# Graph layers with the centred rows in PSUM and fewer waits on TensorE

### Which function is being tuned?

```python
def layer(h, params):
    W, b, g, beta = params
    h = h * norm_out
    agg = jax.ops.segment_sum(h[src], dst, num_segments=n)
    agg = agg * norm_in
    out = agg @ W + b
    out = _layer_norm(out, g, beta)
    out = jax.nn.gelu(out, approximate=False)
    return (out, None)
h, _ = jax.lax.scan(layer, features, (Ws, bs, ln_g, ln_b))
return _layernorm(x + h, axis=-1)
```

### What does the change do?

The centred rows go to two PSUM banks, `ps_z` (used in the setup only) and the fifth bank of `ps_a`; they are scaled in place there, and GELU reads them there. The wait of the products for a free `ps_y` bank moves from TensorE to GpSimd's subtraction, so TensorE waits once per node tile, for the low half. In the edge part TensorE no longer waits for the copy and the first column of five tiles earlier; the wait for the selection stays, and the vector engine makes that selection after it. The vector engine also waits at the end of the setup for the DMA that clears the row buffer.

```diff
+        ps_t = [ps_z[:, :], ps_f[4]]
...
             def low(j, c, k):
 
+                pool.wait_ge(t_ok, done(j - 1))
                 pool.wait_ge(hi_ok, done(j + 1))
                 pool.sem_inc(tick, 1)
                 g.tensor_tensor(s_lo[:, k, :, :], agg_t[:, :, bass.ds(c * P, P)], s_hi[:, k, :, :].bitcast(f32),
...
             link(v.tensor_tensor(q0[:, :], scan_q, sum_q, ALU.subtract))
+            dve.wait_ge(h_clear, 16)
             v.engine_nop().then_inc(setup_ok, 1)
...
-                v.scalar_tensor_tensor(rows[:, k, :], ps_y[k][:, :], mv[:, k, 0:1], gam,
+                v.scalar_tensor_tensor(ps_t[k], ps_y[k][:, :], mv[:, k, 0:1], gam,
                                        ALU.subtract, ALU.mult).then_inc(t_ok, 1)
...
-                v.scalar_tensor_tensor(rows[:, k, :], rows[:, k, :], rstd[:, k:k + 1], bet[:, :],
+                v.scalar_tensor_tensor(ps_t[k], ps_t[k], rstd[:, k:k + 1], bet[:, :],
                                        ALU.mult, ALU.add).then_inc(u_ok, 1)
...
-                a.activation(rows[:, 2 + k, :], rows[:, k, :], ACT.Gelu).then_inc(h_ok, 1)
+                a.activation(rows[:, 2 + k, :], ps_t[k], ACT.Gelu).then_inc(h_ok, 1)
...
                         pe.wait_ge(sel_ok, i + L * 2 + k + 1)
                         pe.sem_inc(pe_tick, 1)
-                        pe.wait_ge(ev_ok, done(i + k - GS + 1))
-                        pe.wait_ge(edge_ok, done(i + k - GS + 1))
-                        pe.sem_inc(pe_tick, 1)
                         for b in range(KB):
...
-                        pe.wait_ge(t_ok, done(j + k - 1))
+                        pe.wait_ge(lo_ok, done(j + k + 1))
                         pe.sem_inc(pe_tick, 1)
                         mm(ps_y[k][:, :], ones2[:, :], b_rows[:, :], start=True, stop=False)
-                        pe.wait_ge(hi_ok, done(j + k + 1))
-                        pe.sem_inc(pe_tick, 1)
                         for b in range(KB):
                             mm(ps_y[k][:, :], s_hi[:, k, b, :], w_hi[:, b, :], start=False, stop=False)
                             mm(ps_y[k][:, :], s_hi[:, k, b, :], w_lo[:, b, :], start=False, stop=False)
-                        pe.wait_ge(lo_ok, done(j + k + 1))
-                        pe.sem_inc(pe_tick, 1)
                         for b in range(KB):
```

### What did one profiled run look like?

How to read it: one execution, slowest core, us unless ns; L and a number is a source line. 1 busy time by engine, 2 the same in 40 slices (tenths; PEclk the granted TensorE clock), 3 DMA queues, 4 the chain that set the end, 5 groups by cost and what they waited for, 6 DMA issues and landing times.

```text
span 1702.5 us, 32481 instructions
## 1 busy us (share of the span) xinstructions
PE 1158.6 (68%) x6235; PEld 870.7 (51%) x6236; DVE 1040.4 (61%) x2198; ACT 484.7 (28%) x833; POOL 931.1 (55%) x1093
## 2 busy tenths in 40 slices
PE   7864485795776966957966994789667799970000
PEld 7643144664655646646645664666456666640000
DVE  6634784383473554743844693359743369977998
ACT  4333301232323323322323332333233333320010
POOL 1754003464455555644655574557556556767886
PEclk9755587897988989978979997899899999995555
DMA  0930003415325235144135215521255511129997
GB/s 23 373 116 3 1 1 101 122 68 164 90 81 173 74 106 160 62 140 119 68 124 162 79 74 162 147 87 74 91 162 168 170 56 74 75 95 346 393 393 298
DMA packets 98946, 224.43 MB, mean 132 GB/s; under 512 B 15408, under 2 KB 15408, under 8 KB 98880
## 3 DMA queue, kind: packets, MB, share of 16 engines
q0 software_dynamic: 34432, 104.72, 20.5%
q1 hardware_dynamic: 64448, 119.06, 19.1%
HBM read 137.91 MB, written 85.82 MB: 131 GB/s over the span
## 4 chain that ended last, share of the span: by engine, by line
PE 45%; DVE 18%; issue 14%; POOL 7%; ACT 5%; DVEq 4%; DMA 4%; ACTq 1%; POOLq 0%; SPq 0%
PE ps_a L1223 17%; DVE rows L896 8%; PE ps_y L1243 6%; PE ps_y L1248 5%; PE ps_y L1244 5%; POOL agg_t L521 4%; ACT agg_t L1029 3%; DVE stats L881 3%; POOL rstd L528 3%; DMA rows<-h_rows,slot 2%; PE ps_y L1239 2%; PE ps_a L1135 2%; DVE agg_t L643 2%; ACT agg_t L994 1%; DVEq L843 1%
## 5 line engine op out<-in xcount | busy, mean ns | idle before, releaser
L1223 PE MATMUL ps_a<-sel,rows 128*128 128x128 f32 x2560 | 390.4, 307 | 265.1 <-DMA rows<-h_rows,slot 109.6
L1223 PEld LDWEIGHTS ps_a<-sel,rows 128*128 128x128 f32 x2560 | 350.4, 215 | 306.8 <-issue 304.0
L464 POOL DMA_INDIRECT rows<-h_rows,slot x290 | 277.5, 957 | 263.3 <-issue 141.6
L472 POOL TENSOR_TENSOR s_lo<-agg_t,s_hi 128x512 fp32r<-128x512 f32 x168 | 215.7, 1286 | 216.9 <-ACT s_hi L1034 216.9
L1029 ACT ACTIVATE agg_t<-ps_a 128x508 f32 x320 | 190.7, 596 | 487.2 <-PE ps_a L1223 486.6
L1243 PE MATMUL ps_y<-w_hi,s_hi 128*128 128x512 f32 x672 | 285.1, 424 | 15.7 <-ACT s_hi L1034 15.7
L817 DVE TENSOR_SCALAR sel<-iota,rel,wgt 128x128 f32<-128x128 f32 x336 | 119.5, 358 | 283.4 <-PE ps_a L1223 223.7
L1244 PE MATMUL ps_y<-w_lo,s_hi 128*128 128x512 f32 x672 | 267.8, 399 | 0.0
L896 DVE SCALAR_TENSOR_TENSOR rows<-rows,rstd,bet 128x512 f32<-128x512 f32 x168 | 252.7, 1508 | 0.0
L1039 ACT ACTIVATE rows<-rows 128x512 f32<-128x512 f32 x168 | 105.9, 632 | 371.4 <-DVE rows L896 369.2
L1248 PE MATMUL ps_y<-w_hi,s_lo 128*128 128x512 f32 x672 | 187.0, 400 | 0.0
(11 more groups left out here) (205 smaller groups left out, 1131.7 us busy)
## 6 DMA issues: line engine op xcount, KB each, us to landing
h_rows<-rows SPq DMA_DIRECT2D x168, 256.0 KB, 2.0
h_rows<-agg_t SPq DMA_DIRECT2D x1, 20480.0 KB, 59.3
agg_t<-in_x SPq DMA_DIRECT2D x78, 256.0 KB, 5.7
out<-agg_t SPq DMA_DIRECT2D x78, 256.0 KB, 5.3
w_raw<-in_Ws SPq DMA_DIRECT2D x32, 256.0 KB
rows<-h_rows,slot POOLq DMA_INDIRECT x290, 3.7
rows<-in_ln_g SPq DMA_DIRECT2D x8, 256.0 KB, 3.7
bet<-in_ln_b SPq DMA_DIRECT2D x8, 256.0 KB, 4.1
```

The lines of the kernel that those rows point to most:

```text
L464: g.indirect_dma_start(out=rows[:, k % GS, :], out_offset=None, in_=table[:, :], in_offset=bass.IndirectOffsetOnAxis(ap=slot[:, k:k + 1], ...
L472: g.tensor_tensor(s_lo[:, k, :, :], agg_t[:, :, bass.ds(c * P, P)], s_hi[:, k, :, :].bitcast(f32), ALU.subtract).then_inc(lo_ok, 1)
L1223: m = mm(ps_a[k % GS][:, b, :], rows[:, k % GS, b * P:(b + 1) * P], sel[:, k % 2, :], start=True, stop=True)
```

### How fast was the old version?

| | before |
|---|---|
| median of 3 runs (lowest to highest) | 1705.87 us (1703.67 to 1709.65) |
| profiled execution, its own time | 1704.23 us |
| its span | 1702.5 us |
| PE (TensorE matmuls) busy | 1158.6 us, 68% |
| DVE (vector engine) busy | 1040.4 us, 61% |
| POOL (GpSimd) busy | 931.1 us, 55% |
| ACT (ScalarE) busy | 484.7 us, 28% |
| chain that ended last: PE, DVE, issue, POOL | 45%, 18%, 14%, 7% |

### Did it help?

New time over old: 1.0201, so slower.

The changed kernel takes 1742.16 us (median of 8 runs, 1736.79 to 1746.54) against 1706.86 us (8 runs, 1703.67 to 1712.2): a ratio of 1.0201, 95% interval 1.0180 to 1.0222. It is 2% slower. The profiled execution took 1739.44 us, its span 1737.7 us.

A forecast was written before the change was run, and what follows sets the result against it. The vector engine's scaling was taken to pace the dense part; 17 us gained there, minus 11 at layer starts, plus 2 from the drain and 6 on edges, made 14 us less: 1692 us, range 1674 to 1714.

The forecast's parts named there:

- What limits the dense part: Dense part: the vector engine's scaling, every 3.51 us, sets the pace; with rows in PSUM scaling costs about 0.75 us.
- TensorE's own tile at 3.2 us: Dense part: without the stop between bias product and first weight product, TensorE needs about 3.2 us per tile.
- The new loop: Dense part, through centring, GpSimd and TensorE: two tiles take 6.75 us, 3.38 per tile, saving some 17 us over 168 tiles.
- The layer starts: Start of each layer's dense part: TensorE stands until the first low half, about 1.4 us later, costing 11 us over 8 layers.
- The drain: The drain, once in each of 8 layers: gains 0.25 us each, 2 us in all.
- The edge part: Edge tiles: one group of waits less on TensorE saves 0.03 us each over 320 tiles, 10 us at best, 6 likely.
- The way to the other side: Dense loop: hand-offs cost 0.2 us more each, 3.58 per tile; no edge gain, about 1732 us; chance of slower 0.21.

### Why was the prediction wrong?

The forecast was 1692 us, 14 us less; measured were 35 us more. The main cause: the change lets GpSimd's subtraction wait for the centring of two tiles earlier and TensorE's bias product for that subtraction. That closes a loop of 7.2 us over two node tiles, 3.60 us per tile in place of 3.435, and makes TensorE stand for 4 us at each layer's start. With these waits put back, and the rows still in PSUM, the kernel took 1695.8 us where the kernel before took 1712.3, a ratio of 0.9893 in place of 1.0201.

- **What limits the dense part (wrong).** The forecast took the vector engine for the pace, since its scaling came every 3.51 us, and put the mean distance of tiles near 3.48. TensorE's own bias products were 3.42 us apart at the same time. The vector engine lagged behind without holding anyone; only in the last two layers, for about 24 of the 152 distances, had the lag grown enough for TensorE to go at 3.5 us. There was little to win: 3.435 against 3.42 is 2 us over 152 distances. The scaling did fall from 1.51 to 0.75 us on average. In the kernel before, the 144 scalings that ran beside a subtraction of GpSimd took 1.64 us on average and the 24 that ran beside none 0.74; with the rows in PSUM the mean is 0.75. The Trainium skill's page SBUF — State Buffer, section "Who interferes with whom", says that an instruction of the vector engine with two inputs in SBUF contends with one of GpSimd that reads SBUF; the trace agrees. None of this reached the end: the shorter wait on edges alone gives a ratio of 0.9896, and with the rows in PSUM added it is 0.9893.
- **TensorE's own tile at 3.2 us (wrong).** The forecast expected a shorter tile without the wait between the bias product and the first weight product. The distance of these two has a median of 0.43 us before and 0.39 after, and a tile still takes 3.42 us wherever the loop does not hold it. The gap was charged to a semaphore that had long been reached; nearly all of it stands behind the 2-row bias product whether a wait follows or not.
- **The new loop (seen, mis-sized).** The forecast counted 6.75 us for two tiles: 3.65 from the end of a product to the next bias product of the bank, and 3.1 for that product. Measured are 3.78 (976.03 to 979.81) and 3.42, 7.2 us. The hand-offs were right, 0.49 us for 0.5; the product is the term that failed, 0.3 us too short, because the gap behind the bias product was expected to go. Against a true base of 3.435 the 17 us of gain became 25 us of loss. That this loop is the cause is shown by one run: with only the wait for the bank back on TensorE, the distances are 3.42 us and the ratio falls from 1.0201 to 1.0019.
- **The layer starts (direction right, half the size).** Forecast were 1.4 us in each of eight layers, 11 us; measured are 23.6. Two terms were left out. The bias product ran in the idle time before and now runs behind the wait. At full clock a start took 5.4 us before, and 7.3 after where 128-row products were put into the wait: 1.9 each, 15 us. And the granted clock: after 3.9 to 4.2 us of standing its mean over the first tile was 0.50 to 0.65 in all eight layers; before, after 1.8 to 2.3 us of standing, it was 0.75 to 0.79 in five and 1.00 in three. The changed kernel loses 15.6 us by it (74.3 against 58.7 with the clock held), the kernel before 7.5 (50.7 against eight starts of 5.4): some 8 us more in these two executions. In two other traces with the dense waits of the kernel before the clock fell in eight and in three starts, so this share differs by some us between executions. The Trainium skill's page TensorE: Matmul & The Clock Gate, section "What's actually happening", says that the default state is throttled and activity releases the throttle; the starts after 4 us of standing agree, and the three that kept 1.00 show that a stand of 1.9 us need not cost the clock.
- **The drain (2 us forecast).** The turns between layers and the last part are 2.0 us shorter in sum, which is no more than the setup differs between traces of the same work.
- **The edge part (direction right).** The forecast was 6 us, 10 at best. The edge parts are 13.3 us shorter in the changed kernel's trace, of which 8.0 are a shorter busy time of the products, which the wait does not explain, and 10.3 us shorter with the shorter wait alone. Over six traces TensorE's idle time there fell by 3 to 9 us, so the forecast's size is about right. As a ratio the shorter wait alone is worth more, 0.9896 (0.9866 to 0.9927), some 17 us; the difference stays open. The wait that went had nothing left to wait for, since the selection is made after what it waited for, and it stood between the release of the last real wait and the product.
- **The way to the other side.** The forecast named this loop as its strongest risk, at 3.58 us per tile and 1732 us. Measured were 3.60 and 1742, but the nearness is luck: it had each hand-off cost 0.2 us more, and it was the product that took longer. It deserved more than the forecast's chance of 0.21, since by the forecast's own count the loop, 3.38, lay only 0.1 us under the pace that it was to beat, 3.48.

By steps, as ratios to the kernel before: shorter wait on edges 0.9896; with the rows in PSUM 0.9893; with TensorE waiting once for its operands, for the low half ahead of the bias product, 1.0019; with the bank's wait on GpSimd 1.0201.

### What carries over to other kernels?

Fold waits into one only where the one that stays comes last anyhow. Moving the wait for a free accumulator up to the producer of an operand takes away the slack between them: the producer's time joins the loop of the accumulator, here 1.28 us and two hand-offs. Read the pace from the starts of the engine that is waited for, not from the period of an engine that lags; and before a wait is put at the start of a stage, see what now runs behind it and how long TensorE stands.

### What did the runs show of the hardware that was not expected?

Work on TensorE did not by itself keep its clock. Twelve products of 512 columns with 2 rows in both operands ran back to back from 967.54 us, and the granted clock was 0.50 by 970; in all eight layers it fell by the first tile, and no layer start was under 8.8 us. Twelve products of 512 columns with 128 rows, in the same place, left it at 1.00, and all eight starts took 7.28 to 7.60 us, although TensorE stood idle for 1.0 to 1.3 us behind them. With these idle products of 128 rows the kernel was 1% faster, a ratio of 1.0092 against 1.0192 with those of 2 rows. The Trainium skill's page TensorE: Matmul & The Clock Gate, section "What's actually happening", says that the clock follows how busy TensorE has been recently; the run with 128 rows agrees, the one with 2 rows does not, and it is the measurement that counts.

GpSimd's small step on one value per row (adding epsilon) took 599 ns on average before and 223 with the rows in PSUM, though its own operands did not change. In the kernel before it took 0.66 us in the 144 tiles in which it ran beside a scaling of the vector engine, and 0.22 in the 24 in which it did not. Both kinds in the trace of the kernel before, the first at the start of a dense part, where no scaling runs yet, the second beside the scaling of 1000.97 us:

```profile
952.88 0.23 POOL L478 TENSOR_SCALAR var<-mv 128x1 f32<-128x1 f32 x1
...
1002.16 0.66 POOL L478 TENSOR_SCALAR var<-mv 128x1 f32<-128x1 f32 x1
```

So the contention runs both ways here: the scaling with both inputs in SBUF slowed a GpSimd instruction that has one value per row.
